# Four attention heads in four row groups, three split products each, with unused bfloat16 products in front of each row pair

## The chip, the cores and the metric

The kernel runs on one core of one Trainium2 chip. The time is the device time of one execution in microseconds (us), from the first to the last instruction with what lies around them. A second number, the span, comes from one execution taken by the hardware profiler. TensorE multiplies matrices (its weight loads are listed apart, as PEld), VectorE (DVE), ScalarE (ACT) and GpSimd (POOL) work element by element, and SyncE (SP) issues most of the DMA transfers.

## The reference

The input is x, 4 sequences of 1024 tokens with 128 features, in float32. Cut to what matters:

```
x = x + lru(layernorm(x))            # linear recurrence with 64 complex states
z = layernorm(x)
a = rmsnorm(z, ln1_w)
q, k, v = a @ wq.T, a @ wk.T, a @ wv.T          # 16 heads of 8 features
probs = softmax(q k^T / sqrt(8))                # 1024 x 1024 for each head and sequence
h = z + (probs v) @ wo.T
logits = rmsnorm(h, ln2_w) @ gate_w.T           # 8 experts, the best 2 of each token
h = h + sum of expert(e, rmsnorm(h)) * share    # silu(x w1) * (x w3), then w2; 256 wide
out = x + h
```

64 score matrices of 1024 x 1024 (4 sequences, 16 heads) are the bulk of the work.

## The kernel before

Three stages follow each other. The first does the recurrence and the projections to q, k and v, one sequence at a time. ScalarE rounds q and k to float32r (the high part, line 800), VectorE writes what is left (the low part, line 1073), and SyncE stores both parts in the DRAM arrays `q_parts` and `k_parts` (`save_parts`, line 321).

The second stage is attention, over 16 quads. A quad is one sequence and four heads; there are two buffers (slots) of `qpack`, `kpack` and `vpad`, used in turn. A head has 8 features, and its scores are computed as split products: high and low parts of q and k are stacked along the contraction, 4 x 8 = 32 rows, and two more rows carry the negated maxima (ROWS = 34). Two heads lie at partitions 0 and 64 of the buffers, two more behind them in the free dimension.

Each quad needs every score twice. **Row pairs** (`score_rows`, line 1273): two heads' scores with queries on the partitions, 2 x 512 keys, from which VectorE takes the maximum of each query (line 1084). There are 32 pairs in a quad. VectorE splits the maxima in two parts, TensorE transposes them (line 1339), ScalarE copies them to `mtr`, and SyncE places them as the last two rows of `qpack` (`place_maxima`, line 348). **Column products** (`score_cols`, line 1322): 128 keys on the partitions, 512 queries, less the maximum; ScalarE takes the exponential into `prob`, a ring of eight buffers (line 853). Then `weigh_values` (line 1332) multiplies the four heads' probabilities by the values, each head in its own 32 columns of the array. Of these 64 column units a quad has 16 groups of four heads.

TensorE's order is written out in `group(g, ...)`: column product 1, a row pair, column products 2 and 3, a row pair, column product 4, then the weighing of group g - 1, then small items (transposed outputs, line 1385, and the pieces of the next stage's front: lines 1348 to 1366). The pairs of groups 0 to 3 belong to the quad itself, those of groups 4 to 15 to the quad that follows, so the last quad has none in groups 4 to 15. Column products use three PSUM banks in turn, each free once its exponential is done; row pairs use four banks, two for a pair. The first 24 pairs run before everything else (the opening), six more in the opening's first three groups.

While attention runs, GpSimd does the front of the third stage for finished tokens: it adds h, takes its mean square, and normalises (`sum_h`, `norm_h`). The start value of the inverse root is made by VectorE with integer operations (`seed`, lines 1133 and 1136), then GpSimd does three Newton rounds. It picks two experts (`pick_two`), computes places, and scatters the rows with indirect DMAs (line 634). Between, it refills a slot: clears the maxima rows of `qpack` (line 450) and copies the values (line 465).

The third stage runs 80 tiles of 128 sorted tokens through their experts. TensorE does products up (line 1498), a transpose (1508) and down (1518); four tiles at a time it transposes x (`turn_x`), which ScalarE copies (`save_x`, line 899). The fronts of the last two token blocks lie at fixed tiles of this stage (`LATE`). At the end GpSimd gathers two expert rows for each token (line 734), and VectorE adds them.

Semaphore waits order all this; nothing is planned at run time.

Of the kernel before, what the change touches and what calls it, by code (L numbers as in the profile page):

```python
# [14 lines left out]
P = 128  # L15
# [10 lines left out]
CROSS = PARTS * PARTS * HD  # L26
ROWS = CROSS + PARTS
ODD = 64
# [34 lines left out]
def build_program(nc, x, nu2, theta2, gamma_row, b_pack, b_swap, c_re_t, c_im_t, d_t, ln1, ln2,  # L63
# [3 lines left out]
    with ctx:  # L67
# [3 lines left out]
        def sem(name):  # L71
# [3 lines left out]
        q_parts = nc.dram_tensor("q_parts", [QUADS * CROSS, HQ * L], F32).ap()  # L75
        k_parts = nc.dram_tensor("k_parts", [QUADS * CROSS, HQ * L], F32).ap()
# [29 lines left out]
        ident = sb("ident", [P, P])  # L106

# [23 lines left out]
        smax = sb("smax", [P, 2, 2, HQ // 2, 4, 2])  # L131
        nmax = sb("nmax", [P, 2, HQ // 2, 4])
        mpart = sb("mpart", [P, 2, PARTS, HQ // 2, 4])
# [16 lines left out]
        weigh = sb("weigh", [P, 2, 4])  # L150
        tanh = sb("tanh", [P, 4])
# [38 lines left out]
        q_clear = sem("q_clear")  # L190
# [9 lines left out]
        f_mean, f_seed, f_norm, f_gap, f_hot, f_tanh = (  # L200
            sem(n) for n in ("f_mean", "f_seed", "f_norm", "f_gap", "f_hot", "f_tanh"))
# [28 lines left out]
        PACK = 16 * 6  # L230
# [65 lines left out]
        LATE_SEED = {12: 6, 31: 7}  # L296
# [6 lines left out]
        def _(sp):  # L303
# [6 lines left out]
            def save_parts(b):  # L310

                for part, (ready, first) in enumerate(((hi_ready, 1), (lo_ready, 3))):
                    for w, dram in enumerate((q_parts, k_parts)):
                        sp.wait_ge(ready, b * 2 + (w + first))
                        for j in range(NQ):
                            rows = dram[bass.ds(b * (NQ * CROSS) + j * CROSS, CROSS), :]
                            if w == 0:
                                both = rows.rearrange("(g o d) (h l) -> g (d h) o l", g=PARTS, o=PARTS, h=HQ)
                            else:
                                both = rows.rearrange("(o g d) (h l) -> g (d h) o l", g=PARTS, o=PARTS, h=HQ)  # L320
                            sp.dma_start(both[part],
                                         qk2[32 * j:32 * j + 32, w, part, :].bitcast(F32).unsqueeze(1)
                                         .to_broadcast([32, PARTS, L])).then_inc(parts_out, 16)

            def load_k(n, slot):

                for par in range(2):
                    r = par * ODD
                    sp.dma_start(
                        kpack[r:r + CROSS, slot, :, :].bitcast(F32),  # L330
                        k_parts[bass.ds(n * CROSS, CROSS), :]
                        .rearrange("r (a b l) -> r a b l", b=2, l=L)[:, :, par, :]).then_inc(pack_in[slot], 16)

            def load_q(n, slot, half):

                for par in range(2):
                    r = par * ODD
                    sp.dma_start(
                        qpack[r:r + CROSS, slot, half, :, :].bitcast(F32),
                        q_parts[bass.ds(n * CROSS, CROSS), :]  # L340
                        .rearrange("r (a b l) -> r a b l", b=2, l=L)[:, :, par, half * HALF:(half + 1) * HALF]
                    ).then_inc(pack_in[slot], 16)

            def place_maxima(slot, half):

                for par in range(2):
                    r = par * ODD + CROSS
                    sp.dma_start(
                        qpack[r:r + PARTS, slot, half, :, :].rearrange("p a q -> p (a q)").bitcast(F32),
                        mtr[16 * par:16 * par + 16, :]).then_inc(m_placed, 16)  # L350
# [4 lines left out]
            sp.wait_ge(parts_out, (B - 1) * BATCH_PARTS)  # L355
# [1226 lines left out]
```

## Time and profile before

| | us |
|---|---|
| three runs, median (lowest to highest) | 1235.07 (1224.66 to 1239.53) |
| the profiled execution, its own time | 1228.6 |
| its span | 1226.8 |
| TensorE busy | 1005.9 |
| VectorE busy | 836.2 |
| ScalarE busy | 666.3 |
| GpSimd busy | 418.3 |

The mean clock granted to TensorE was 0.914 of full speed. Busy times overlap, so they do not add up to the span. A row of the profile has line and engine, operation, tiles (out<-in), and a count. In the groups there follow the busy time, the mean of one in ns, and the idle time of the engine in front of them with what ended it. In the order of time the row begins with start and length in us, and brackets at its end hold the idle time in front.

### The profile page before, as it was taken

Reading aid. Unit: us, or ns where it says so; the run is one execution under the profiler, and the core shown is the slowest. Engines: PE = TensorE matmul, PEld = TensorE weight load, DVE = VectorE, ACT = ScalarE, POOL = GpSimd, SP = SyncE. Lnnn points to the kernel's source line nnn. Section 1 sums busy time; section 2 is a strip of 40 time slices with the busy share of each in tenths; the row PEclk is TensorE's granted clock in tenths of the full one; section 3 lists DMA queues with packets and bytes.
Section 4 is the critical chain, followed back from the end, with each engine's and each line's share of the span. In section 5 each row is a group of like instructions: output and inputs, shape, how many; then the busy total and the mean of one; then the engine's idle time right before and its main releaser. Section 6 shows DMA issues by size and latency. Waiting matters only on the chain. (4 is left out here: it accounts for less than half of the span.)

```text
span 1226.8 us, 21943 instructions
## 1 busy us (share of the span) xinstructions
PE 1005.9 (82%) x5592; PEld 472.9 (39%) x5592; DVE 836.2 (68%) x1286; ACT 666.3 (54%) x1382; POOL 418.3 (34%) x767
## 2 busy tenths in 40 slices
PE   0156666999999999999999999999999968777850
PEld 0034442333333344344344344434443235554530
DVE  5667658789888778888888888888884013232552
ACT  1001111577777677777777777777776534333320
POOL 6103310010110143433433523524522434644576
PEclk9978776899999989999999999999998579988985
DMA  8954566010100110100101101101100012212342
GB/s 269 383 190 137 137 172 172 1 36 10 36 26 10 37 28 10 44 25 20 43 11 33 43 10 35 43 10 35 44 1 2 17 36 64 73 50 70 96 130 71
DMA packets 61944, 81.56 MB, mean 66 GB/s; under 512 B 8512, under 2 KB 39488, under 8 KB 61504
## 3 DMA queue, kind: packets, MB, share of 16 engines
q1 hardware_dynamic: 45808, 51.93, 14.8%
q10 hardware_dynamic: 11984, 20.59, 4.6%
q0 software_dynamic: 4096, 8.40, 2.3%
q8 instruction: 24, 0.39, 0.1%
q14 instruction: 32, 0.26, 0.1%
HBM read 32.12 MB, written 48.23 MB: 65 GB/s over the span
## 5 line engine op out<-in xcount | busy, mean ns | idle before, releaser
L1084 DVE TENSOR_REDUCE smax<-ps 128x2 f32<-128x1024 f32 x512 | 601.7, 1220 | 96.7 <-PE ps L1273 93.5
L853 ACT ACTIVATE prob<-ps 128x512 f32<-128x512 f32 x1024 | 528.8, 603 | 160.2 <-PE ps L1322 157.5
L1322 PE MATMUL ps<-qpack,kpack 34*128 34x512 f32 x1024 | 383.8, 458 | 23.6 <-ACT prob L853 11.7
L1273 PE MATMUL ps<-kpack,qpack 34*128 34x512 f32 x1024 | 314.2, 452 | 10.0 <-DVE smax L1084 9.3
L1322 PEld LDWEIGHTS ps<-qpack,kpack 34*128 34x128 f32 x1024 | 172.9, 189 | 297.2 <-ACT prob L853 250.2
L1332 PE MATMUL ps<-prob,vpad 128*32 128x512 f32 x2048 | 284.7, 629 | 0.0
L1273 PEld LDWEIGHTS ps<-kpack,qpack 34*128 34x128 f32 x1024 | 138.3, 189 | 41.3 <-DVE smax L1084 28.5
L450 POOL MEMSET qpack<- 2x2048 f32 x32 | 57.6, 1799 | 207.9 <-PE ps L1322 205.2
L1190 DVE TENSOR_TENSOR prob<-ps,prob 128x256 f32<-128x256 f32 x80 | 33.9, 424 | 104.9 <-ACT prob L906 104.0
L1498 PE MATMUL ps<-w,ws 128*128 x160 | 89.1, 642 | 15.3 <-ACT ws L899 14.5
L906 ACT ACTIVATE prob<-ps 128x256 f32<-128x256 f32 x80 | 30.8, 385 | 86.3 <-PE ps L1498 86.3
L734 POOL DMA_INDIRECT vall<-by_expert_rows,slot_all x64 | 60.8, 949 | 35.7 <-issue 35.4
L634 POOL DMA_INDIRECT by_expert_rows<-qk,slots x64 | 62.5, 976 | 23.9 <-issue 17.1
L1518 PEld LDWEIGHTS ps<-w,prob 128*128 128x128 f32 x320 | 47.3, 198 | 56.1 <-issue 56.1
L1332 PEld LDWEIGHTS ps<-prob,vpad 128*32 128x32 f32 x2048 | 41.0, 109 | 66.6 <-ACT prob L853 44.8
L1518 PE MATMUL ps<-w,prob 128*128 x320 | 52.9, 289 | 10.7 <-DVE prob L1198 10.7
L544 POOL TENSOR_TENSOR zres<-zres,qk 128x512 f32 (+1 forms) x8 | 10.2, 1278 | 147.1 <-ACT qk L828 125.0
L1122 DVE RECIPROCAL rden<-ps 128x16 f32<-128x16 f32 x32 | 8.2, 257 | 59.3 <-PE ps L1385 59.3
L471 POOL TENSOR_TENSOR zres<-xacc,mv 128x1024 f32 (+1 forms) x4 | 7.6, 1903 | 115.8 <-DVE ws L1066 115.8
L1260 PE MATMUL ps<-wC,wk 128*128 128x128 f32 x128 | 26.2, 341 | 21.7 <-DVE wk L1043 21.7
L1248 PE MATMUL ps<-ws,wB 128*128 128x512 f32 x32 | 19.0, 748 | 30.3 <-ACT ws L789 30.3
L580 POOL TENSOR_TENSOR qk<-logit 128x64 f32<-128x64 f32 x32 | 8.4, 294 | 101.1 <-ACT logit L832 91.2
(211 smaller groups left out, 881.4 us busy)
## 6 DMA issues: line engine op xcount, KB each, us to landing
by_expert_rows<-prob ACTq DMA_DIRECT2D x4, 4864.0 KB, 30.9
q_parts<-qk SPq DMA_DIRECT2D x32, 256.0 KB, 3.8
k_parts<-qk SPq DMA_DIRECT2D x32, 256.0 KB, 4.0
kpack<-k_parts SPq DMA_DIRECT2D x32, 256.0 KB, 3.9
qpack<-q_parts SPq DMA_DIRECT2D x64, 128.0 KB, 3.3
vall<-by_expert_rows SPq DMA_DIRECT2D x80, 64.0 KB, 1.8
by_expert_rows<-vall SPq DMA_DIRECT2D x80, 64.0 KB
w<-w_t SPq DMA_DIRECT2D x3, 1024.0 KB, 10.1
```

The source lines that it names most:

```text
L450: gp.memset(qpack[r:r + PARTS, slot, :, :, :].bitcast(F32), 0.0).then_inc(q_clear, 1)
L634: gp.indirect_dma_start(by_expert_rows, bass.IndirectOffsetOnAxis(ap=slots[:, s, k:k + 1], axis=0), h_nrm[:, k * H:(k + 1) * H], None).the ...
L734: gp.indirect_dma_start(y_two[:, t % 4, s, :], None, by_expert_rows, bass.IndirectOffsetOnAxis(ap=slot_all[:, s, t:t + 1], axis=0)).then_i ...
L853: act.activation(prob[:, v % RING, :], bank(col_bank(pos, kind)), ACT.Exp).then_inc(col_free, 1)
L906: act.activation(gact[:, j % 4, :], ps[:, UP_BANK + j % 2, 0:INTER], ACT.Silu).then_inc(gate_done, 1)
L1084: dve.tensor_reduce(smax[:, half, :, pair, qt, kh], ps[:, first:first + 2, :], AX_X, ALU.max).then_inc(row_free, 1)
L1190: dve.tensor_tensor(hid[:, j % 4, :], ps[:, UP_BANK + j % 2, INTER:2 * INTER], gact[:, j % 4, :], ALU.mult).then_inc(hid_done, 1)
L1273: ins = pe.matmul(bank(first + par), qpack[r:r + ROWS, slot, half, pair, qt * P:(qt + 1) * P], kpack[r:r + ROWS, slot, pair, kh * HALF:(kh ...
L1322: pe.matmul(bank(col_bank(pos, kind)), kpack[r:r + ROWS, slot, head // 2, kt * P:(kt + 1) * P], qpack[r:r + ROWS, slot, half, head // 2, : ...
L1332: pe.matmul(ps[32 * head:32 * head + VW, PV_BANK, :], vpad[:, slot, kt, head, :], prob[:, v % RING, :], start=(kt == 0), stop=(kt == TILES ...
L1498: pe.matmul(bank(UP_BANK + j % 2), x_T[:, group % 2, k * P:(k + 1) * P], w13[:, :, bass.ds(e, 1), :].rearrange("p n a c -> p n (a c)"), st ...
L1518: ins = pe.matmul(ps[:, Y_BANK + j % 2, 0:H], hid_T[:, j % 4, c * P:(c + 1) * P], w2[:, bass.ds(e, 1), c, :].rearrange("p a h -> p (a h)") ...
```

## The change

It has five parts.

1. Four heads lie at partitions 0, 32, 64 and 96 of `qpack` and `kpack`, one in each row group of the array. The low-by-low product is left out: three terms, 24 rows, and two rows for the maxima (26). The row pairs use 24 rows, the column products 26. The pair order is changed: the even pair of a group takes heads 2 and 3, the odd one heads 0 and 1. The loads of `qpack` and `kpack` are four DMAs for each former two.
2. `keep_busy` issues unused bfloat16 products, 128 rows deep, 128x512, into the bank that the pair then overwrites: one in front of an even pair, two in front of an odd pair, none in the opening. In the last quad they stand where pairs are missing.
3. The maxima rows of `qpack` are no longer cleared; `kpack` is set to 1.0 once. The refill of a slot is the copy of the values alone.
4. The start value of the inverse root is a power (-0.5) on GpSimd; VectorE's `seed` goes, and two Newton rounds stay.
5. The four weighing products of a group signal once, by four; ScalarE's `save_x` comes one tile earlier.

```diff
-CROSS = PARTS * PARTS * HD
+TERMS = 3
+CROSS = TERMS * HD
 ROWS = CROSS + PARTS
-ODD = 64
+LANE = 32
...
+        busy = sb("busy", [P, HALF], BF16)
...
-        qpack = sb("qpack", [P, 2, 2, HQ // 2, HALF], F32R)
-        kpack = sb("kpack", [P, 2, HQ // 2, L], F32R)
+        qpack = sb("qpack", [P, 2, 2, HALF], F32R)
+        kpack = sb("kpack", [P, 2, L], F32R)
...
             def load_k(n, slot):
 
-                for par in range(2):
-                    r = par * ODD
-                    sp.dma_start(
-                        kpack[r:r + CROSS, slot, :, :].bitcast(F32),
-                        k_parts[bass.ds(n * CROSS, CROSS), :]
-                        .rearrange("r (a b l) -> r a b l", b=2, l=L)[:, :, par, :]).then_inc(pack_in[slot], 16)
+                for h in range(HQ):
+                    sp.dma_start(kpack[LANE * h:LANE * h + CROSS, slot, :].bitcast(F32),
+                                 of_head(k_parts, n, h)).then_inc(pack_in[slot], 16)
...
             def refill(i, slot, base, kind):
 
-                gp.wait_ge(col_full, base + (col_pos(UNITS - 1, kind) + 1))
-                gp.wait_ge(vpad_in, 2 * i + (2 + slot))
+                gp.wait_ge(pv_done, i * (2 * UNITS) + ((slot + 1) * UNITS + RING))
                 gp.sem_inc(passed, 1)
-                clear_maxima(slot)
-                gp.wait_ge(q_clear, 4 * i + (2 * slot + 6))
-                gp.wait_ge(pv_done, i * (2 * UNITS) + ((slot + 1) * UNITS + RING))
                 fill_values(2 * i + (2 + slot), slot)
...
-                gp.tensor_scalar(var, rstd, 1.0 / H, EPS, ALU.mult, ALU.add).then_inc(f_mean, 1)
+                step(gp.tensor_scalar(var, rstd, 1.0 / H, EPS, ALU.mult, ALU.add))
+                step(gp.tensor_tensor(rstd, var, power[:, :], ALU.pow))
...
-                gp.wait_ge(f_seed, t + 1)
-                for _ in range(3):
+                for _ in range(2):
...
-                if j % 4 == 3 and j + 1 < TILES_T:
+                if j % 4 == 2 and j + 2 < TILES_T:
                     save_x(j // 4 + 1)
...
+            def keep_busy(n, b):
+
+                for _ in range(n):
+                    pe.matmul(bank(b), busy[:, 0:P], busy[:, :], start=True, stop=True)
+
             def score_rows(p, slot, base, opening=False):
 
                 pos = pair_pos(p, opening)
-                half, pair, qt, kh = p // 16, p % 16 // 8, p % 8 // 2, p % 2
+                half, pair, qt, kh = p // 16, 1 - p % 2, p % 16 // 4, p % 4 // 2
                 first = (6 - 2 * (p % 2)) if opening and p < 16 else row_banks(pos)
                 if not opening or p >= 2:
                     pe.wait_ge(row_free, base + (pos - 1))
-                for par in range(2):
-                    r = par * ODD
-                    ins = pe.matmul(bank(first + par), qpack[r:r + ROWS, slot, half, pair, qt * P:(qt + 1) * P],
-                                    kpack[r:r + ROWS, slot, pair, kh * HALF:(kh + 1) * HALF], start=True, stop=True)
+                if not opening:
+                    keep_busy(1 + p % 2, first)
+                for n in range(2):
+                    r = (2 * pair + n) * LANE
+                    ins = pe.matmul(bank(first + n), qpack[r:r + CROSS, slot, half, qt * P:(qt + 1) * P],
+                                    kpack[r:r + CROSS, slot, kh * HALF:(kh + 1) * HALF], start=True, stop=True)
                 ins.then_inc(row_full, 1)
...
-                    r = head % 2 * ODD
+                    r = head * LANE
 
                     free_col(base, pos)
-                    pe.matmul(bank(col_bank(pos, kind)), kpack[r:r + ROWS, slot, head // 2, kt * P:(kt + 1) * P],
-                              qpack[r:r + ROWS, slot, half, head // 2, :],
+                    pe.matmul(bank(col_bank(pos, kind)), kpack[r:r + ROWS, slot, kt * P:(kt + 1) * P],
+                              qpack[r:r + ROWS, slot, half, :],
                               start=True, stop=True).then_inc(col_full, 1)
...
                     elif has_next:
                         score_rows(2 * g - 8 + k, 1 - slot, lines + ROW_ITEMS)
+                    else:
+                        if g == 4 and k == 0:
+                            pe.wait_ge(row_free, O_LAST)
+                        keep_busy(1 + k, 2 - row_banks(O_LAST))
```

## Rows read from the trace of the kernel before

**Rows 1.** The page: busy time and share of the span of each engine.
```profile
PE 1005.9 (82%) x5592; PEld 472.9 (39%) x5592; DVE 836.2 (68%) x1286; ACT 666.3 (54%) x1382; POOL 418.3 (34%) x767
```
**Rows 2.** The page's groups of instructions: count, busy us, mean ns, idle before.
```profile
L1084 DVE TENSOR_REDUCE smax<-ps 128x2 f32<-128x1024 f32 x512 | 601.7, 1220 | 96.7 <-PE ps L1273 93.5
L853 ACT ACTIVATE prob<-ps 128x512 f32<-128x512 f32 x1024 | 528.8, 603 | 160.2 <-PE ps L1322 157.5
L1322 PE MATMUL ps<-qpack,kpack 34*128 34x512 f32 x1024 | 383.8, 458 | 23.6 <-ACT prob L853 11.7
...
L1332 PE MATMUL ps<-prob,vpad 128*32 128x512 f32 x2048 | 284.7, 629 | 0.0
```
**Rows 3.** Order of time, one group: start us, length us, engine, line, tiles.
```profile
401.53 0.50 PE L1322 MATMUL ps<-qpack,kpack 34*128 34x512 f32 x1
...
401.87 0.39 PE L1322 MATMUL ps<-qpack,kpack 34*128 34x512 f32 x1
...
402.10 0.39 PE L1322 MATMUL ps<-qpack,kpack 34*128 34x512 f32 x1
402.15 2.06 ACT L853 ACTIVATE prob<-ps 128x512 f32<-128x512 f32 x4 [0.62 <-PE ps L1322]
...
402.80 0.49 PE L1322 MATMUL ps<-qpack,kpack 34*128 34x512 f32 x1
...
403.22 1.06 PE L1332 MATMUL ps<-prob,vpad 128*32 128x512 f32 x8
...
404.22 0.50 PE L1322 MATMUL ps<-qpack,kpack 34*128 34x512 f32 x1
```
**Rows 4.** Who waited for whom: us in total, times, longest.
```profile
PEld ps L1322 <- ACT prob L853: 250.2, 405, 2.8
```
**Rows 5.** Order of time, two changes between full-array and row-grouped products.
```profile
910.29 0.42 PEld L1385 LDWEIGHTS ps<-ident,oT 128*128 128x128 f32 x4 [0.84 <-issue]
...
910.87 0.18 PEld L1322 LDWEIGHTS ps<-qpack,kpack 34*128 34x128 f32 x1 [0.17 <-issue]
...
216.51 0.80 PE L1273 MATMUL ps<-kpack,qpack 34*128 34x512 f32 x2 [0.34 <-DVE smax L1084]
217.23 1.22 PE L1464 MATMUL ps<-w,ident 128*128 128x512 f32 x1
```
**Rows 6.** The last quad: a window's busy times and clock, then order of time.
```profile
940.00:950.00 10.00, 9.48 (x34) 3.88 (x34) 0.00 (x0) 4.65 (x11) 4.67 (x9) 0.50 0.01 3
...
960.50 0.64 PE L1366 MATMUL ps<-hot,tri 128*128 128x32 f32 x2
...
973.09 1.22 PE L1322 MATMUL ps<-qpack,kpack 34*128 34x512 f32 x3
...
975.30 1.93 PE L1332 MATMUL ps<-prob,vpad 128*32 128x512 f32 x8
977.16 1.22 PE L1322 MATMUL ps<-qpack,kpack 34*128 34x512 f32 x3
...
990.56 0.23 POOL L666 CAST qk<-qk 128x56 int32<-128x56 f32 x1
```
**Rows 7.** GpSimd's clearing of maxima; seed, copy of x, gathers in the third stage.
```profile
POOL qpack L450 <- PE ps L1322: 205.2, 9, 75.8
...
1073.87 0.17 DVE L1133 TENSOR_SCALAR small<-small 128x4 int32<-128x4 int32 x1 [8.23 <-POOL small L553]
...
PE ps L1498 <- ACT ws L899: 14.5, 18, 0.9
...
1141.34 1.07 POOL L734 DMA_INDIRECT vall<-by_expert_rows,slot_all  x1 [16.55 <-issue]
```
**Rows 8.** SyncE: DMA issues ahead of the attention, and its longest wait.
```profile
178.22 1.37 SPq L329 DMA_DIRECT2D kpack<-k_parts  x2
...
186.40 3.15 SPq L321 DMA_DIRECT2D q_parts<-qk  x4
...
SPq L348 <- ACT mtr L823: 533.8, 31, 28.9
```

More of the change, by code:

```diff
@@ L150, in build_program @@
         weigh = sb("weigh", [P, 2, 4])
+        power = sb("power", [P, 4])
         tanh = sb("tanh", [P, 4])
@@ L344, in place_maxima @@
-            def place_maxima(slot, half):
[L346 to L350, printed above, removed]
+                            rows = dram[bass.ds(b * (NQ * TERMS * LANE) + j * (TERMS * LANE), TERMS * LANE), :]
+                            whole = qk2[LANE * j:LANE * j + LANE, w, part, :].bitcast(F32)
@@ new lines, in save_parts @@
+                            if part == 0:
+                                both = (0, 2, 1) if w == 0 else (0, 3, 2)
+                                sp.dma_start(rows.rearrange("(o r) l -> r o l", o=TERMS)[:, both[0]:both[1]:both[2], :],
+                                             whole.unsqueeze(1).to_broadcast([LANE, 2, L])).then_inc(parts_out, 16)
+                            else:
+                                o = 2 if w == 0 else 1
+                                sp.dma_start(rows[o * LANE:o * LANE + LANE, :], whole).then_inc(parts_out, 16)
@@ L352, in _ @@
+            def place_maxima(slot, half):
+                for part in range(PARTS):
+                    sp.dma_start(qpack[CROSS + part:P:LANE, slot, half, :].bitcast(F32),
+                                 mtr[16 * part:16 * part + 16, :]).then_inc(m_placed, 16)
             BATCH_PARTS = 16 * 2 * PARTS * NQ
@@ L430, in _ @@
             gp.memset(ones[:, :], 1.0).then_inc(consts, 1)
+            gp.memset(power[:, :], -0.5).then_inc(consts, 1)
+            gp.memset(busy[:, :], 1.0).then_inc(consts, 1)
             gp.iota(iota_t[:, :], pattern=[[1, TILES_A]], base=0, channel_multiplier=0,
@@ L1156, in dve_quad @@
                     split_maxima(0, following + (pair_pos(15) + 1), own + 3)
-                    maxima(16, 20, following)
-                    if t is not None:
-                        seed(t, own + 5)
-                    maxima(20, PAIRS - 2, following)
-                    finish_o(quad, 1, following + (O_LATE + 1), row_banks(O_LATE), own + (5 + extra))
+                    maxima(16, PAIRS - 2, following)
+                    finish_o(quad, 1, following + (O_LATE + 1), row_banks(O_LATE), own + 5)
                 else:
@@ L1165, in dve_quad @@
                     finish_o(quad, 1, O_LAST + 2, FINAL_BANK, own + 3)
-            with loop(dve, 0, 2) as i:
+            with loop(dve, 0, QUADS // 2 - 1) as i:
                 own = i * (2 * PER_QUAD) + start
@@ L1213, in _ @@
                     save_ht(j - 1)
-                if j in LATE_SEED:
-                    seed(LATE_SEED[j], start)
-                    start += 1
                 if j >= COMBINE and (j - COMBINE) % 4 != 3:
```

111 lines of the change are left out of this document (37 added, 74 removed).

## The prediction

> **What bounds the kernel now.** I read the page first. TensorE is busy 82% of the span [rows 1]; an eye on busy shares alone would call it the bound and take a packing of four heads in four row groups for a gain. The groups of instructions put the numbers beside each other: 1024 column products and 2048 for the weighing, against 512 maxima of 1.22 us on VectorE and 1024 exponentials on ScalarE. Neither of these fills its time: VectorE waits 93.5 us for TensorE, ScalarE 157.5 [rows 2].
>
> So I went to the order of time in one group of four heads (one key tile, half the queries), at full clock [rows 3]. The reader is to see a loop of five links. The first column product starts at 401.53. Its exponential starts at 402.15, 0.62 later; four take 2.06, so one takes 0.51 and ends at 402.66. That frees a bank for the group's last column product at 402.80 (+0.14). The eight weighing products start 0.42 behind it (403.22), and the next group's first column product 1.00 behind these (404.22). The sum is 0.62 + 0.51 + 0.14 + 0.42 + 1.00 = 2.69 us. TensorE's other work, two row pairs and two column products, lies inside the 1.27 us from 401.53 to 402.80 and is not what ends it: the last product waits for ScalarE [rows 4]. VectorE needs 2 x 1.22 = 2.44 for the maxima of a group [rows 2]. A faster packing of the score products therefore shortens nothing as long as this loop stays; longer work in front of the last column product does lengthen it.
>
> **What a product costs on TensorE, by its neighbours.** A 512-column product whose weights were loaded ahead lasts 0.39, one that starts with its load 0.50: the load shows 0.11 [rows 3]. Within one layout the starts are one step of 0.23 apart (401.87, 402.10). Where the layout changes, the next weight load does not begin one step on, but 0.42 to 0.43 on, with nothing waited for that the trace names: row-grouped column product to weighing, 402.80 to 403.22. That is load 0.11, step 0.21 to 0.23, and about 0.1 with nothing. Four full-array transposes back to a row-grouped product show the same hole: their last load ends at 910.71, the next load starts at 910.87 [rows 5]. At half clock, row pair to full array, it is 216.51 to 217.23, 0.72, for a step of 0.43 [rows 5].
>
> The Trainium skill, "TensorEngine Tiling (Array Packing)", section Key Properties, says that a change of tiling mode, not only of tile, drains the engine. By that rule the change's full-array products in front of 26-row ones drain it four more times per group; the holes at the changes above agree with it.
>
> **The change, part by part.** (1) Score products in four row groups, 26 rows deep for the columns, 24 for the row pairs. Depth sets no time in any row here, the columns do; heads in other row groups can run at once. (2) One unused 128x512 product before the even pair and two before the odd pair, all 128 rows, outside the opening. The program has 512 row pairs, of which 24 + 6 are in the opening: 482 pairs, 241 groups, 723 unused products; the last twelve groups get 36 more in the place of missing pairs. No row of the trace is a bfloat16 product of this shape. From below it costs a step, 0.23, with its load hidden; from above, layout change and load shown, 0.43. I take 0.38 for the first of a run (load half shown, since the operand is half as wide as the float32r ones whose load is shown in full) and 0.61 for two.
>
> The new group in TensorE's order, at full clock: first column product up to the change of layout 0.43; unused product 0.38; row pair of heads 2 and 3 with column product 1 beside it, then column product 2 behind head 2 in the same row group, 0.43 + 0.23 = 0.66; two unused ones 0.61; row pair of heads 0 and 1 with column product 3 in the fourth row group 0.43; weighing 0.99. Sum 3.50 against 2.69, and now nothing of it is covered by ScalarE: its exponential is done 1.13 after the group's start, the last column product starts at 2.08. So +0.81 a group: 241 x 0.81 = +195 us. ScalarE (2.06) and VectorE (2.44 and the small chain) fit under 3.5 and only wait more.
>
> (3) End quad. Its groups 4 to 15 have no row pairs; the granted clock is 0.50 from 940 to 950, and a group takes 4.07 (973.09 to 977.16) against 2.69 [rows 3, 6]. Unused products keep TensorE occupied there: 0.43 + 0.38 + 0.43 + 0.61 + 0.43 + 0.99 = 3.27 at full clock. What counts is the stretch up to the prefix product at 960.5, six groups; from there the order of GpSimd (place, scatter, table) runs about 30 us whatever TensorE does, to 990.6 [rows 6]. Gain 6 x 0.8, some 4 us. A short stretch near 430 is as slow, for three groups; if the full-array work carries the clock over it, it gives 0 to 4 us; I take 3.
>
> (4) Sweeps and small parts. POOL's memsets of the maxima rows (32 x 1.8 us) go; GpSimd waited 205 us in front of them [rows 7], and they cost nothing now. The seed leaves VectorE for a power on GpSimd, one Newton round fewer: in the early fronts hidden, in the late ones VectorE stood up to 8.2 us for it [rows 7] and TensorE behind VectorE. But TensorE then waits for the normalised rows of the same chain anyway, so what is won is the seed's round trip 0.5 and four steps of 0.29: 1.7 us; a power on 128x4 has no row; 0.2 to 1 us each, twice. ScalarE's copy of x goes out one tile earlier: 14.5 us of TensorE's waiting in 18 pieces [rows 7]. Most of this comes before GpSimd's chain, or behind its 64 gathers of 1.25 us, which run from 1141.3 to the end [rows 7]; by the positions up to tile 41, ten pieces of 0.8 can move that start. With the norm I take 7 us in all, 0 to 15 as bounds.
>
> (5) Queues. The loads of q and k are 24 DMA issues for the first two quads in place of 12. SP needs about 0.65 us for each (8.1 us from 178.22 to 186.4 for 12) [rows 8]. Quad 0 is complete some 4 us later, of which the products of the last batch cover a part: +1.5 us. In the loop SP stands 534 us waiting for maxima [rows 8]; six more issues a quad are hidden by that, and if not cost 4 us a quad. Bytes fall. Four increments of the weighing become one: its waiter needs all four.
>
> Sum: 1228.6 + 195 - 4 - 3 - 7 + 1.5 = 1411. The profiled execution lies 6.5 below the median of the three runs, 1235.07, so 1418. With the unused product's bounds (0.32 to 0.43 for the first, 0.55 to 0.66 for two) the group is 3.38 to 3.60: 1389 to 1442.
>
> **Rivals.** *A, no hole at a change.* Unused products queue like any others: load 0.11, then steps of 0.23 for column product, unused, pair, column product 2, two unused: the last column product starts at 1.49 in place of 1.27. +0.22 x 241 = 53, less 12.5 and with the 6.5: 1276. For it: the steps of rows 3; against: every change of layout in rows 3 and 5.
> *B, not slower.* The unused products vanish in the 1.27 us that the last column product waits for ScalarE. That decides at one price: 0.80 + 3d must stay under 1.27, so d at most 0.16 us, without holes. Then groups stay at 2.69, the cold stretches gain (2.69 against 4.07 in nine groups, 12 us), the experts 7: 1217, and with all 14.5 us of the copy 1209. Against it: no 512-column product steps faster than 0.23 at full clock. The Trainium skill, "TensorE: Matmul & The Clock Gate", section Back-to-back issue gap, gives about 131 ns a product for a sustained stream of 512 columns, which would pass; its Part 3 gives 3.07 times for four row tiles, which here would shorten only what is not the bound.
> *C, the clock.* If it falls as it did at 940 and stays at 1.2 GHz, changes of layout cost 0.72 and weighing 1.86 [rows 5, 6]: 0.72 + 0.67 + 1.15 + 1.1 + 0.72 + 1.86 = 6.2 a group, +846, 2070; fallen for a third of the time 1635. For: at 940 the engine had lost only its row pairs, and all pairs now have fewer rows, with more holes between. Against: three full-array products a group are new.
> *D, the products are not issued as written* or not kept: then the four groups stand alone, the loop is 2.69, and the clock decides; 1215 if it holds.
>
> **How the numbers follow.** The forecast 0.58 (1380 to 1450). A 0.14, B and D together 0.20 (1195 to 1235), C 0.08. A measurement of this kernel tells about 2%, 25 us, from no change. B and D lie half below 1210: faster 0.11, same 0.10, slower 0.79. The range takes in half of B, all of A and the forecast with its bounds: 1215 to 1460; out are the lower half of B and C.
>
> **What would show it.** Right: a group's first column product to the next 3.4 to 3.6 us apart; each unused product 0.3 to 0.45 behind a column product and a pair's load 0.3 to 0.45 behind it; VectorE and ScalarE waiting about 1.2 us a group for TensorE; the clock at 1.00 through the last quad; the last column product behind the odd pair, no longer behind an exponential. Wrong: unused products one step apart across layouts (A), periods of 2.7 with the last column product still waiting for ScalarE (B), a clock of 0.5 in attention slices (C). The weakest term is the price of the 128x512 bfloat16 product, three times in every group: 0.05 us on each is 36 us.

## The result, and the profile after

| | before | after |
|---|---|---|
| median, us | 1230.79 | 1386.04 |
| lowest to highest | 1224.66 to 1239.53 | 1378.32 to 1392.79 |
| profiled execution, us | 1228.6 | 1380.46 |
| its span | 1226.8 | 1378.7 |
| mean granted clock | 0.914 | 0.926 |

The ratio after to before is 1.1253, with an interval of 1.1145 to 1.1362: 12.5% slower, against 14.8% forecast (1418 over 1235.07; the median before is now of four executions). Here and below, some executions of a kernel run at a lower granted clock and take some per cent longer: the medians take them in, the ratios leave them out. The profiled executions differ by 151.9 us.

The busy times of the page, to be held against [rows 1]:

```profile
PE 1164.4 (84%) x6265; PEld 471.4 (34%) x6351; DVE 851.7 (62%) x1270; ACT 720.5 (52%) x1382; POOL 355.6 (26%) x712
```

TensorE's share rose by two points while its busy time rose by 158.5 us. Nobody who reads shares alone sees that the bound has moved. The groups of instructions of the page, against [rows 2] (columns as there: busy us, mean ns, idle before and what ended it), do show it:

```profile
L1068 DVE TENSOR_REDUCE smax<-ps 128x2 f32<-128x1024 f32 x512 | 618.7, 1226 | 244.3 <-PE ps L1241 244.2
L837 ACT ACTIVATE prob<-ps 128x512 f32<-128x512 f32 x1024 | 581.4, 596 | 262.9 <-PE ps L1290 231.2
L1290 PE MATMUL ps<-qpack,kpack 26*128 26x512 f32 x1024 | 441.4, 477 | 2.3 <-ACT prob L837 1.7
...
L1228 PE MATMUL ps<-busy 128*128 128x512 bf16 x673 | 221.9, 390 | 1.0 <-issue 1.0
```

VectorE's waiting for TensorE went from 93.5 to 244.2 us, ScalarE's from 157.5 to 231.2, and the column products wait for nothing: 2.3 us in all, 23.6 before. Their weight loads still stand 140.4 us behind an exponential in the table of waits (250.2 before [rows 4]); below, that is the 0.84 in front of the load at 605.46, in which the weighing keeps the array busy, and no longer a wait in front of the group's last product. The order of time on TensorE, one group at full clock, against [rows 3]:

```profile
602.09 0.50 PE L1290 MATMUL ps<-qpack,kpack 26*128 26x512 f32 x1
602.52 0.39 PE L1228 MATMUL ps<-busy 128*128 128x512 bf16 x1
602.84 0.50 PE L1241 MATMUL ps<-kpack,qpack 24*128 24x512 f32 x2
602.85 0.71 PE L1290 MATMUL ps<-qpack,kpack 26*128 26x512 f32 x2
603.50 0.61 PE L1228 MATMUL ps<-busy 128*128 128x512 bf16 x2
604.03 0.50 PE L1241 MATMUL ps<-kpack,qpack 24*128 24x512 f32 x2
604.04 0.49 PE L1290 MATMUL ps<-qpack,kpack 26*128 26x512 f32 x1
604.46 1.07 PE L1300 MATMUL ps<-prob,vpad 128*32 128x512 f32 x8
605.46 0.50 PE L1290 MATMUL ps<-qpack,kpack 26*128 26x512 f32 x1
```

From start to start: 0.43 + 0.32 + 0.66 + 0.53 + 0.43 + 1.00 = 3.37 us, where the loop over ScalarE took 2.69 [rows 3]. The weight loads of the same group have the holes (idle time in brackets):

```profile
602.52 0.10 PEld L1228 LDWEIGHTS ps<-busy 128*128 128x128 bf16 x1 [0.25 <-issue]
...
604.03 0.18 PEld L1241 LDWEIGHTS ps<-kpack,qpack 24*128 24x128 f32 x2 [0.42 <-issue]
```

At each change of layout the next load begins only when the array has nearly finished the last product, and so it is no longer hidden. It lasts 0.10 for a bfloat16 operand and 0.18 for the float32r ones. From start to start that makes 0.43 across a change out of a score product and 0.32 across one out of an unused product.

The last quad and the start of the experts, against [rows 6]:

```profile
1132.38 0.49 PE L1290 MATMUL ps<-qpack,kpack 26*128 26x512 f32 x1
...
1135.50 0.49 PE L1290 MATMUL ps<-qpack,kpack 26*128 26x512 f32 x1
...
1159.19 1.09 PE L1458 MATMUL ps<-ident,vall 128*128 128x128 f32 x4 [11.99 <-DMA vall<-by_expert_rows]
```

A group takes 3.12 there (4.07 before), at a granted clock of 1.00 in each ten microseconds from 1110 to 1140. The first transpose of the experts' x starts at 1159.19, against 995.29 before; from there to the end are 219.5 us, against 231.5. So up to the experts the kernel lost 163.9 us and in them it won 12.0, which makes the 151.9.

One stretch of attention fell to half clock; before, attention had been at full clock from 450 to 930 (stretches of ten us: busy time and count of each engine, then the granted clock, DMA share, GB/s):

```profile
760.00:770.00 10.00, 10.00 (x31) 2.52 (x27) 3.85 (x4) 3.96 (x7) 4.35 (x13) 0.50 0.05 15
```

What TensorE did just before, in order of time:

```profile
755.47 0.96 PE L1328 MATMUL ps<-wgate,qk 128*128 128x8 f32 x8
```

These are the gate's products, eight columns each. The clock is 1.00 from 757 to 758 and 0.50 from 759. The same products stand at five other places of attention (from 526.0, 640.7, 882.1, 996.9 and 1111.5), and behind those the clock stayed. So they stand in front of the fall, but do not bring it by themselves.

### The profile page after: what moved, and what is told of

Same layout as the page of the kernel before. It is cut to its first block and busy times, and to the rows that moved or that the text cites. A ratio compares the mean times of both kernels' runs of the same rounds, so it can differ in the third digit from the quotient of the medians.

```text
span 1378.7 us, 23472 instructions
## 1 busy us (share of the span) xinstructions
PE 1164.4 (84%) x6265; PEld 471.4 (34%) x6351; DVE 851.7 (62%) x1270; ACT 720.5 (52%) x1382; POOL 355.6 (26%) x712
## 5 line engine op out<-in xcount | busy, mean ns | idle before, releaser
L1068 DVE TENSOR_REDUCE smax<-ps 128x2 f32<-128x1024 f32 x512 | 618.7, 1226 | 244.3 <-PE ps L1241 244.2
L837 ACT ACTIVATE prob<-ps 128x512 f32<-128x512 f32 x1024 | 581.4, 596 | 262.9 <-PE ps L1290 231.2
L1290 PE MATMUL ps<-qpack,kpack 26*128 26x512 f32 x1024 | 441.4, 477 | 2.3 <-ACT prob L837 1.7
L1241 PE MATMUL ps<-kpack,qpack 24*128 24x512 f32 x1024 | 263.5, 513 | 29.8 <-issue 19.8
L1300 PE MATMUL ps<-prob,vpad 128*32 128x512 f32 x2048 | 277.9, 615 | 0.0
L1290 PEld LDWEIGHTS ps<-qpack,kpack 26*128 26x128 f32 x1024 | 166.7, 184 | 167.4 <-ACT prob L837 140.4
L1228 PE MATMUL ps<-busy 128*128 128x512 bf16 x673 | 221.9, 390 | 1.0 <-issue 1.0
L1241 PEld LDWEIGHTS ps<-kpack,qpack 24*128 24x128 f32 x1024 | 97.0, 187 | 180.3 <-issue 161.1
L1228 PEld LDWEIGHTS ps<-busy 128*128 128x128 bf16 x759 | 52.9, 97 | 155.8 <-issue 111.6
L453 POOL COPY vpad<-vall 128x256 f32 (+1 forms) x16 | 6.3, 398 | 364.6 <-PE ps L1300 356.0
```

What stands on the lines that cost most here:

```text
L837: act.activation(prob[:, v % RING, :], bank(col_bank(pos, kind)), ACT.Exp).then_inc(col_free, 1)
L1068: dve.tensor_reduce(smax[:, half, 2 * pair:2 * pair + 2, qt, kh], ps[:, first:first + 2, :], AX_X, ALU.max).then_inc(row_free, 1)
L1228: pe.matmul(bank(b), busy[:, 0:P], busy[:, :], start=True, stop=True)
L1241: ins = pe.matmul(bank(first + n), qpack[r:r + CROSS, slot, half, qt * P:(qt + 1) * P], kpack[r:r + CROSS, slot, kh * HALF:(kh + 1) * HALF ...
L1290: pe.matmul(bank(col_bank(pos, kind)), kpack[r:r + ROWS, slot, kt * P:(kt + 1) * P], qpack[r:r + ROWS, slot, half, :], start=True, stop=Tr ...
L1300: ins = pe.matmul(ps[32 * head:32 * head + VW, PV_BANK, :], vpad[:, slot, kt, head, :], prob[:, v % RING, :], start=(kt == 0), stop=(kt == ...
```

## The experiments

The theory was the forecast's: the loss is what the unused products and their changes of layout add to TensorE's order, past the point where ScalarE hides it. Rivals were the clock, the price of the products by themselves without a change of layout, and the new score layout. All times are medians; each ratio is to runs of the kernel before on the same chip. Where a whole stretch is compared, it is two quads (32 groups with their small items) at full clock, from one set of the gate's products to the next: 93.8 us in the kernel before (754.5 to 848.3) and 114.7 in the changed one (526.0 to 640.7). "L1228" and so on are the lines of each kernel's own listing; the unused products are the ones that read `busy`.

### The change without any unused product

```diff
-                if not opening:
-                    keep_busy(1 + p % 2, first)
...
-                        keep_busy(1 + k, 2 - row_banks(O_LAST))
+                        pass
```

> The changed kernel without any unused product (none in front of the pairs, none in the last quad). Theory (layout changes): the rest of the group no longer leaves its row-grouped layout, so the last column product waits for the exponential again and a group takes 2.69 us where the clock is full: 1380 - 241 x 0.68 = 1216 us if the clock holds. Rival (the clock): without full-array work in front of the pairs the granted clock falls to 0.5 in attention slices, groups there take about 4.1, and the time is 1300 to 1550. Rival (the four row groups themselves cost something): groups stay above 3.0 at full clock.

Measured: 1472.0 us (1444.73 to 1508.27), where the kernel before took 1235.11. The executions lie too far apart for a ratio. The mean granted clock was 0.685 in the profiled one, 0.702 in the fastest. One stretch of 100 us, then a group at full clock, of which this trace has some between 250 and 300:

```profile
700.00:800.00 100.00, 93.99 (x390) 28.78 (x386) 56.04 (x58) 52.32 (x99) 16.25 (x32) 0.51 0.05 18
...
257.10 0.49 PE L1288 MATMUL ps<-qpack,kpack 26*128 26x512 f32 x1
...
258.36 0.50 PE L1288 MATMUL ps<-qpack,kpack 26*128 26x512 f32 x1 [0.30 <-ACT prob L837]
...
259.79 0.50 PE L1288 MATMUL ps<-qpack,kpack 26*128 26x512 f32 x1
```

What follows: at full clock a group takes 2.69 and its last column product waits for ScalarE, as the theory has it, but the clock did not hold. This is rival C, and it is real, only not for the change as it stands. With four row groups alone the granted clock is at its lower level (1.2 GHz) for most of attention (0.50 to 0.79 in the stretches from 300 to 1200), and the kernel is slower than with the unused products: by 86 us in the medians, and its fastest execution is 52 us behind the slowest of the changed kernel. The unused products do what they are there for. That they are also what makes the kernel 155 us slower than the one before, the next runs show.

### The same number of unused products, in one row group

```diff
                 for _ in range(n):
-                    pe.matmul(bank(b), busy[:, 0:P], busy[:, :], start=True, stop=True)
+                    r = (2 - n) * 2 * LANE
+                    pe.matmul(bank(b), busy[r:r + ROWS, 0:P], busy[r:r + ROWS, :], start=True, stop=True)
```

(In the last quad the second place writes one bank further.)

> The changed kernel with as many unused products of 512 columns, but 26 rows deep in the row group of the pair's first head, so that the layout does not change. Theory: no holes of 0.1 us and no shown loads; the products queue by steps of 0.21 to 0.23 in one row group beside the others, the last column product is ready after about 1.3 us, a group takes 2.7 to 2.8 at full clock, in all 1215 to 1240 us, less if nothing else changes and more only if the clock falls. Rival (it is the columns of the unused products that cost, not the layout): a group takes about 3.3 as in the changed kernel, 1370 us. Rival (clock): slices at 0.5, over 1300 us.

Measured: 1243.45 us (1225.74 to 1284.12), ratio 0.9987 (0.9934 to 1.0041). TensorE's order, one group:

```profile
602.34 0.49 PE L1291 MATMUL ps<-qpack,kpack 26*128 26x512 f32 x1
602.35 0.39 PE L1229 MATMUL ps<-busy 26*128 26x512 bf16 x1
...
602.73 0.38 PE L1229 MATMUL ps<-busy 26*128 26x512 bf16 x1
...
602.96 0.37 PE L1229 MATMUL ps<-busy 26*128 26x512 bf16 x1
...
603.61 0.50 PE L1291 MATMUL ps<-qpack,kpack 26*128 26x512 f32 x1
```

The first unused product starts 0.01 after a column product in another row group, the next two are 0.23 apart, and the last column product is where ScalarE lets it be: 603.61 is 1.27 after the first, as in [rows 3]. So 723 products, and as many columns, cost nothing when they change no layout: two quads at full clock take 93.4 us (770.1 to 863.5). The whole of the loss depends on their running over all rows. But the clock did not hold: 0.877 over the span, 0.83 from 800 to 900, and four of the ten executions lie above 1270. Products over 26 rows did not do what those over 128 rows did.

### The unused products in the kernel before

```diff
                     pe.wait_ge(row_free, base + (pos - 1))
+                if not opening:
+                    for _ in range(1 + p % 2):
+                        pe.matmul(bank(first), busy[:, 0:P], busy[:, :], start=True, stop=True)
                 for par in range(2):
```

> The kernel before with the same unused full-array products in front of its row pairs (not in the last quad). Theory: the cost is theirs alone, whatever the packing: the group becomes 0.43 + 0.32 + (pair and two column products in two row groups: 0.66) + 0.53 + (pair, then the last column product behind head 1's pair product: 0.43 + 0.21) + 1.00 = 3.58, so 1228 + 241 x 0.89 = 1440 us. Rival (it is the four row groups and three terms that slow the kernel): close to before, under 1260.

Measured: 1452.3 us (1451.13 to 1545.95), ratio 1.1788 (1.1704 to 1.1872). One group:

```profile
601.22 0.49 PE L1327 MATMUL ps<-qpack,kpack 34*128 34x512 f32 x1
...
603.50 0.39 PE L1327 MATMUL ps<-qpack,kpack 34*128 34x512 f32 x1
603.82 1.06 PE L1337 MATMUL ps<-prob,vpad 128*32 128x512 f32 x8
604.82 0.28 PE L1344 MATMUL ps<-ident,mpart 128*32 128x128 f32 x1
```

3.60 us a group. The unused products alone cost more than the whole change, so the other parts give 66 us of it back. The four row groups shorten TensorE's order in a group by 3.60 - 3.37 = 0.23 us, 55 us in all; the last quad and the small edits are left for the other 11. The 0.23 is won at the end: here the last column product starts 0.34 behind the odd pair (at 603.50) and the weighing 0.32 later, in the changed kernel that product starts with the pair and the weighing 0.43 later.

### All unused products at one place: three, two, one

The next three kernels put them in front of the odd pair alone (n = 3, 2, 1), in the last quad too:

```diff
-                    keep_busy(1 + p % 2, first)
+                    keep_busy(n * (p % 2), first)
...
-                        keep_busy(1 + k, 2 - row_banks(O_LAST))
+                        keep_busy(n * k, 2 - row_banks(O_LAST))
```

Three, as many as in the change, with two changes of layout fewer in a group:

> The changed kernel with all three unused products of a group in front of the odd pair, none in front of the even one; as many columns, two changes of layout fewer per group. Theory: first column product, even pair and column products 1 and 2 together 0.66, three unused 0.32 + 2 x 0.21 = 0.74, odd pair and last column product 0.43, weighing 1.00: 2.83 us a group, 1380 - 241 x 0.54 = 1250 us. Rival (columns alone count): no change, 1380 us. Rival (queued steps without holes, case A): 1380 or below by under 10 us.

Measured: 1262.99 us (1260.0 to 1266.26), ratio 1.0262 (1.0204 to 1.0319), clock 1.00 in all slices from 500 to 900.

```profile
598.93 0.50 PE L1290 MATMUL ps<-qpack,kpack 26*128 26x512 f32 x1
...
599.60 0.82 PE L1228 MATMUL ps<-busy 128*128 128x512 bf16 x3
600.36 0.50 PE L1241 MATMUL ps<-kpack,qpack 24*128 24x512 f32 x2
...
600.79 1.07 PE L1300 MATMUL ps<-prob,vpad 128*32 128x512 f32 x8
```

0.67 + 0.76 + 0.43 + 1.00 = 2.86 in place of 3.37: with the same three products, the second place cost 0.51 us a group (two quads take 101.3 us, so 0.42 with the small items in). It is not a price of work: a third product in the one place takes 0.22 (0.82 to 0.60 for two, next kernel), and the first place separates column product 1 from the pair that it otherwise starts with.

Two:

> The changed kernel with two unused products in front of the odd pair and none in front of the even one (also in the last quad). Theory: the group's products sum to 0.66 + 0.53 + 0.43 + 1.00 = 2.62, under the loop over ScalarE of 2.69, so the unused ones cost nothing any more and the group goes back to 2.69 to 2.75 at full clock. With the clock full in the attention and the 10 us that the experts' stage lost in the changed kernel, 1205 to 1225 us. Rival (each unused product costs its step wherever it stands): 1263 - 241 x 0.21 = 1212 as well, told apart by what the last column product waits for (ScalarE, or nothing) and by the run with one. Rival (clock): with fewer unused products it falls for a part of the attention, 1240 to 1350.

Measured: 1221.02 us (1216.07 to 1224.77), ratio 0.9874 (0.9833 to 0.9915).

```profile
601.32 0.49 PE L1290 MATMUL ps<-qpack,kpack 26*128 26x512 f32 x1
...
601.99 0.60 PE L1228 MATMUL ps<-busy 128*128 128x512 bf16 x2
602.53 0.49 PE L1241 MATMUL ps<-kpack,qpack 24*128 24x512 f32 x2
602.59 0.50 PE L1290 MATMUL ps<-qpack,kpack 26*128 26x512 f32 x1
603.02 1.07 PE L1300 MATMUL ps<-prob,vpad 128*32 128x512 f32 x8
604.02 0.50 PE L1290 MATMUL ps<-qpack,kpack 26*128 26x512 f32 x1
```

2.70 us: the last column product is 0.06 behind the pair and 1.27 behind the first, so ScalarE ends the wait again. In a plain group the floor of 2.69 stands under two products, and three stick out by 0.16. The groups with small items have less room: two quads take 95.8 us (574.5 to 670.3) against 93.8 before, which is 15 us over the 241 groups. One:

> The same with one unused product in front of the odd pair. Theory: 2.41 us of products against the loop of 2.69, so no gain over two of them: 1205 to 1225 us if the clock holds; a fall of the clock in parts of the attention, between the run with none (0.69 on average, 1472) and that with three (0.93), is likely, and then 1250 to 1400. Rival (price per product wherever it stands): 1165 us at full clock.

Measured: 1224.26 us (1219.99 to 1227.39), ratio 0.9897 (0.9845 to 0.9949). The group again takes 2.70 (601.80 to 603.50 to the weighing, and 1.00), with the clock at 1.00 from 500 to 900, and two quads take 94.2 us (580.9 to 675.1). The fall of the clock that was expected as likely came only outside that stretch: 0.50 from 960 to 980, in the last quad. The intervals of the two kernels overlap each other and that of the small edits alone (0.9885, below), so no gain of four row groups with filler over those is shown.

### One in front of each pair

```diff
-                    keep_busy(1 + p % 2, first)
+                    keep_busy(1, first)
...
-                        keep_busy(1 + k, 2 - row_banks(O_LAST))
+                        keep_busy(1, 2 - row_banks(O_LAST))
```

> The changed kernel with one unused product in front of each pair, even and odd: as many as in the run with two at once (two a group), in two places. Theory: 0.43 + 0.32 + 0.66 + 0.32 + 0.43 + 1.00 = 3.16 us a group against 2.70, so 1221 + 241 x 0.46 = 1332 us. Rival (columns alone count): 1221.

Measured: 1355.72 us (1345.05 to 1364.84), ratio 1.1022 (1.0926 to 1.1117).

```profile
600.85 0.49 PE L1290 MATMUL ps<-qpack,kpack 26*128 26x512 f32 x1
...
603.99 0.49 PE L1290 MATMUL ps<-qpack,kpack 26*128 26x512 f32 x1
```

3.14 us a group, 3.16 expected. The same two products a group as in the kernel of 1221.02, at two places in place of one, take 135 us longer. In a plain group the changes of layout cost 0.44; over two quads it is 12.0 us (107.8 against 95.8), so 90 us in all. The rest goes with the clock: this profiled execution was at 0.50 from 740 to 840, where a group takes 5.5. The expectation left that out and came 24 us short. The number of unused products per group is thus not what the clock follows alone; why this one fell is not settled.

### One in front of the odd pair, in two row groups

The fastest version (below) with one unused product more per group, in the score layout of before:

```diff
                     pe.wait_ge(row_free, base + (pos - 1))
+                if not opening and p % 2:
+                    pe.matmul(bank(first), busy[:, 0:P], busy[:, :], start=True, stop=True)
                 for par in range(2):
```

> This is the kernel with the small edits and three unused products at one place of each group of the last quad, plus one unused 128x512 bfloat16 product in front of the odd pair of every group of four heads. The score products stay as they were before the change: two row groups, 34 rows deep. It tells what the four row groups are worth: with them one unused product in the same place cost nothing (a group 2.69 us). My theory: in two row groups the products behind the first column product need more of the 1.27 us that the exponential leaves free. From the order of time with unused products in front of both pairs: first column product 0, second 0.34, third 0.57, unused 0.89, pair 1.21, last column product 1.55, so 0.28 past 1.27. A group then takes about 2.97 us and the median about 1215 + 67 - 5 (the short slow-clock stretch near 430) = 1275 us. Rival, the slack is as large as in four row groups: 2.69 us a group, 1205 to 1215 us, and the clock at full in all slices from 300 on.

Measured: 1268.28 us (1260.38 to 1273.9), ratio 1.0287 (1.0212 to 1.0363).

```profile
724.24 0.49 PE L1314 MATMUL ps<-qpack,kpack 34*128 34x512 f32 x1
...
725.13 0.39 PE L1262 MATMUL ps<-busy 128*128 128x512 bf16 x1
725.45 0.50 PE L1265 MATMUL ps<-kpack,qpack 34*128 34x512 f32 x2
725.78 0.39 PE L1314 MATMUL ps<-qpack,kpack 34*128 34x512 f32 x1
726.11 1.06 PE L1324 MATMUL ps<-prob,vpad 128*32 128x512 f32 x8
```

The last column product starts 1.54 behind the first, as expected, and the group takes 2.87 (1.87 to the weighing, and 1.00). It was put at 2.97 since the weighing was taken to start 0.42 behind that product; it starts 0.33 behind. The clock was 0.97 from 500 to 600 and 0.91 from 600 to 700, so not all of the 53 us over the fastest version are the longer group (two quads at full clock 99.8 us, 45 in all). In four row groups the same product at the same place was free. So the four row groups are worth something, but only as room for other work: they move the point at which TensorE has done its part from past 1.27 us to under it. By themselves they shorten nothing, and they need the filler that they make room for.

### The small edits alone, and with them the last quad

The kernel before with the power on GpSimd in place of VectorE's seed, two Newton rounds, and `save_x` one tile earlier:

```diff
-                gp.tensor_scalar(var, rstd, 1.0 / H, EPS, ALU.mult, ALU.add).then_inc(f_mean, 1)
+                step(gp.tensor_scalar(var, rstd, 1.0 / H, EPS, ALU.mult, ALU.add))
+                step(gp.tensor_tensor(rstd, var, power[:, :], ALU.pow))
...
-                if j % 4 == 3 and j + 1 < TILES_T:
+                if j % 4 == 2 and j + 2 < TILES_T:
```

> The kernel before with the small edits alone: power on GpSimd in place of the seed, two Newton rounds, the copy of x one tile earlier. No row groups, no unused products, the maxima rows still cleared. Theory: 7 us faster than before (0 to 15), 1221 to 1228. Rival (the whole 14.5 us of waiting for the copy and the 7 us hole behind the seed come off the end): 20 us faster, 1210. Rival (the gathers of GpSimd set the end): no change.

Measured: 1218.9 us (1216.35 to 1234.28), ratio 0.9885 (0.983 to 0.9939). By the ratio that is 14 us, twice the 7 expected and at the upper end of the 0 to 15. Then, in the same kernel, three unused products over all rows at the missing odd pair of groups 4 to 15 of the last quad:

```diff
                         score_rows(2 * g - 8 + k, 1 - slot, lines + ROW_ITEMS)
+                    elif k == 1:
+                        if g == 4:
+                            pe.wait_ge(row_free, O_LAST)
+                        for _ in range(3):
+                            pe.matmul(bank(2 - row_banks(O_LAST)), busy[:, 0:P], busy[:, :], start=True, stop=True)
```

> As the run with the small edits, and in the last quad, where pairs are missing, three unused full-array products in one piece in each of groups 4 to 15. Theory: the clock stays at 1.00 there; a group takes 2.9 in place of 4.07, six groups count up to the prefix product: 6 us faster than the small edits alone, 1215 to 1222. Rival (GpSimd's order sets the start of the experts alone): no gain over the small edits.

Measured: 1214.76 us (1208.86 to 1235.02), ratio 0.9833 (0.9778 to 0.9888). One group of its last quad:

```profile
967.73 0.73 PE L1312 MATMUL ps<-qpack,kpack 34*128 34x512 f32 x3
968.39 0.82 PE L1400 MATMUL ps<-busy 128*128 128x512 bf16 x3
...
970.57 0.73 PE L1312 MATMUL ps<-qpack,kpack 34*128 34x512 f32 x3
```

2.84 in place of 4.07 [rows 6]. This is the fastest kernel of the study. Its interval overlaps that of the small edits alone, so that the last quad adds something is likely from the trace and not shown by the times.

### The weighing ahead of the last column product

A try at the loop itself, in the kernel before: its 0.42 + 1.00 behind the last column product are links, so the weighing was moved in front of that product.

```diff
                 rows(1)
-                score_cols(4 * g + 3, 4 * g + 4, slot, base, kind)
...
+                score_cols(4 * g + 3, 4 * g + 4, slot, base, kind)
```

(The second place is behind the weighing.)

> The kernel before with the eight weighing products of a group ahead of its last column product in place of behind it. Theory (a loop over ScalarE with three banks): what bounds is that ScalarE has at most three exponentials ready while the weighing holds TensorE for 1.0 to 1.4 us, wherever it stands. Column product 3 waits for a bank until the last group's fourth exponential is done, then come 0.1 to 0.2, the pair 0.3, weighing 1.0 and the last column product: 2.7 to 2.9 us a group, 1235 to 1280 us in all. Rival (the order is the bound, the weighing could hide behind queued exponentials): 2.5 us a group, VectorE's and ScalarE's own pace, 1190 us.

Measured: 1365.18 us (1360.31 to 1374.9), ratio 1.1112 (1.1043 to 1.1181); a miss of 85 us from the upper end of what was expected. At full clock the group is longer, not shorter, 2.93 from 912.00 to 914.93:

```profile
912.00 0.49 PE L1322 MATMUL ps<-qpack,kpack 34*128 34x512 f32 x2
...
913.27 0.50 PE L1322 MATMUL ps<-qpack,kpack 34*128 34x512 f32 x1 [0.32 <-ACT prob L853]
...
913.93 1.06 PE L1332 MATMUL ps<-prob,vpad 128*32 128x512 f32 x8
```

Two column products now stand together, three banks are full, and TensorE waits for ScalarE in front of the odd pair with the pair and the whole weighing still to come: the same loop, with the pair (0.66) as a further link. Two quads at full clock take 99.3 us (884.4 to 983.7), 5.5 more than before: 41 us over 241 groups, of some 138 lost. The larger part goes with the clock, 0.52 from 500 to 600 and 0.50 from 600 to 700; a plain group took 4.58 there (640.19 to 644.77).

## Why the prediction was right, by its steps

**The loop.** Right. In a plain group two products over all rows fit under it (2.70), three stick out (2.86), and four row groups alone leave it where it is (2.69).

**The price of a change of layout.** Right, and the cause of the loss: the same 723 products cost nothing in one row group, and the second place for them cost 0.51 us a group with no product more. The Trainium skill, "TensorEngine Tiling (Array Packing)", section Key Properties, has the rule that a change of tiling mode drains the engine. In this case's trace the loads at the four added changes have 0.25, 0.23, 0.36 and 0.42 us idle in front of them, which agrees, and with the products in one row group the unused product starts 0.01 behind a column product.

**The price of the unused product.** This is the term that was mis-sized: 0.38 was taken for the first of a run and 0.61 for two; they took 0.32 and 0.53. The load was the reason given for the 0.38, as half shown. At 0.10 it is shown whole, but is itself shorter than the 0.18 of the others, and the product behind it starts without a further hole: 0.10 and a step of 0.22 make the 0.32. The hole of about 0.1 stands at the changes out of a score product (0.43) alone. The group came out at 3.37 in place of 3.50, just under the lower bound of 3.38, and under the 3.4 to 3.6 that was named as the sign of being right. That is 0.13 x 241 = 31 us, about as much as lies between 1418 and 1386.04 (32), or between the 1411 forecast for the profiled execution and its 1380.46; but the other terms were off too, and cancel.

**The rest of the sum.** Over two quads a group lost (114.7 - 93.8) / 32 = 0.65, not the 0.68 of a plain one, so 157 us in all. The last quad gave -5.7 for six groups (forecast -4), the experts -12.0 (forecast -7, for all small parts; the row for ScalarE's copy went from 14.5 to 0.9 us). The stretch near 430, of which 3 us were to be won, stayed: the clock was 0.74 from 470 to 480. A second one came from 759 to 787, at 5.96 a group in place of 3.37 some 12 us. SP's +1.5 did not show: the opening starts no later (188.90, 188.99 before). 1228.6 + 157 - 5.7 - 12 + 12 = 1380, as measured. Against the forecast the groups cost 38 us less (195 to 157), the last quad, the small parts and SP 8 less, and the two stretches at half clock 15 more: one was forecast to go and stayed, the other was not foreseen. That the total is off by no more than 31 is in part luck.

**The power.** It had no row, and was put at 0.2 to 1 us. It is just past the upper end; the plain operation on the same tile in front of it takes a fifth:

```profile
606.64 0.19 POOL L537 TENSOR_SCALAR small<-small 128x4 f32<-128x4 f32 x1 [0.20 <-POOL small L535]
...
606.91 1.05 POOL L538 TENSOR_TENSOR small<-small,power 128x4 f32<-128x4 f32 x1
```

**The rivals.** A (no hole, 1276) and B (hidden, 1209 to 1217) fell for the change as it is: 1386.04, with starts 0.32 to 0.43 apart across layouts, not 0.23, and the last column product free of ScalarE. B's condition, d at most 0.16 us, was right in kind: with two products at one place, two added changes of layout a group and not four, the products vanish in a plain group, and the kernel comes out at 1221.02, near B's number. B was argued against with "no 512-column product steps faster than 0.23"; that holds for products over the same rows and columns only. The eight of the weighing take 1.00 from start to start, and products in different row groups start 0.01 apart. C fell, with the clock at 0.926, but the kernel without the products shows that it had a ground. D fell with 759 loads of `busy` in the trace, 723 and 36.

The Trainium skill, "TensorE: Matmul & The Clock Gate", section Back-to-back issue gap, gives about 131 ns a product in a sustained stream of 512 columns. No row of full-array products here shows it, in runs of up to three: two unused products take 0.61 and three 0.82 against 0.39 for one, steps of 0.21 to 0.22, at full clock. By 131 ns, which is an estimate from that page, the third would have ended 0.17 us sooner and just fitted under 2.69; it did not.

## What to carry to other kernels

Find the loop that sets the period before packing an engine that merely looks busy; here packing made room and no time. Filler that holds the clock belongs in one piece, at a place where the period still has slack for it and its two changes of layout; the same two products cost 135 us more in two pieces, some 90 by their changes of layout and the rest with the clock. A change of layout on TensorE is to be priced like an instruction of its own: start to start it took 0.32 to 0.43 us here, where a step within a layout takes 0.21 to 0.23.

## What the runs showed of the hardware that had not been expected

- Taking work off TensorE can cost time through its clock: with four row groups and no filler the mean granted clock was 0.685 (0.914 before), the time 1472.0 us.
- Two or three products over all 128 rows in each group held the clock at 1.00 in the last quad; one did not (0.50 from 960 to 980). At one place all three numbers held it from 500 to 900. In two row groups one in a group left 0.90 to 0.97 between 400 and 700. The three of the change, over 26 rows, left it at 0.83 from 800 to 900. One in front of each pair left it at 0.50 from 740 to 840, though all ran over 128 rows and TensorE was busy throughout. Between 500 and the last quad, the falls of these kernels stand behind the gate's products of eight columns: 725.6 and a fall at 729 with one in front of each pair, 591.7 and 594 in two row groups, 669.2 and 672, 863.5 and 867 over 26 rows, 755.5 and 758 in the changed kernel. Most sets of these products were followed by no fall; what makes the difference stays open.
- Products in different row groups start together: pair and two column products at 601.32, 601.32 and 601.33.
- A weight load of 128 columns took 0.10 to 0.11 us in bfloat16 and 0.18 to 0.19 in float32r at full clock, and 0.10 and 0.28 at half clock (761.43 and 760.71 in the changed kernel).
